# Weighing of history rows moved to ScalarE, item part as a third product, shorter filler

**Profiler page.** The page is one execution under the profiler, slowest core; times in us unless marked ns, Lnnn a source line. Parts: engine busy times, 40 slices in busy tenths (PEclk is TensorE's granted clock), DMA queues, the critical chain, the costliest instruction groups (busy, mean ns, idle before and its releaser), DMA issues.

```text
span 277.3 us, 1493 instructions; the slowest of 8 cores (276.3 to 277.3 us)
## 1 busy us (share of the span) xinstructions
PE 142.9 (52%) x415; PEld 61.2 (22%) x415; DVE 59.9 (22%) x181; ACT 48.2 (17%) x91; POOL 236.1 (85%) x344
## 2 busy tenths in 40 slices
PE   1013662646364562636454563636465372849684
PEld 1001221221212121221212121221322121323361
DVE  3100101202010101202010114255161136302462
ACT  1000101112010101111111105111210120122333
POOL 4989898989898988989898989898988989898950
PEclk9999997557575557575575555665555768686797
DMA  3210101001010101010101000010101010101120
GB/s 89 21 24 20 24 19 22 20 20 22 19 26 19 24 19 24 19 24 20 23 20 23 20 21 22 19 26 19 25 19 24 19 24 20 24 19 23 22 19 1
DMA packets 5761, 6.28 MB, mean 23 GB/s; under 512 B 2764, under 2 KB 2904, under 8 KB 5752
## 3 DMA queue, kind: packets, MB, share of 16 engines
q0 software_dynamic: 5440, 5.58, 10.0%
q1 hardware_dynamic: 312, 0.60, 0.9%
HBM read 6.17 MB, written 0.00 MB: 22 GB/s over the span
## 4 chain that ended last, share of the span: by engine, by line
POOL 84%; issue 10%; DMA 2%; PE 1%; DVE 0%; POOLq 0%; ACT 0%
POOL hist L268 55%; POOL idle L267 27%; POOL items L268 1%; POOL sparse_rows L268 1%; DMA sparse_rows<-sparse_table,idx 1%; DMA raw<-index 1%; POOLq L81 0%; PE ffn L326 0%; DVE low L656 0%; PE sums L337 0%; PE ffn L344 0%; PE turned L330 0%; PE early_bank L344 0%; ACT score L517 0%; PE ffn L346 0%
## 5 line engine op out<-in xcount | busy, mean ns | idle before, releaser
L268 POOL DMA_INDIRECT hist<-table,idx x160 | 152.5, 953 | 26.4 <-issue 26.4
L267 POOL MEMSET idle<- 128x384 uint8 x170 | 74.0, 435 | 3.6 <-DVE idx L534 3.5
L290 PE MATMUL turned<-packed,hist 128*128 128x128 f32 x80 | 22.0, 427 | 70.1 <-DMA hist<-table,idx 70.1
L296 PE MATMUL pre<-hist_t,w_hist 128*80 128x512 f32 (+1 forms) x42 | 39.5, 1042 | 10.9 <-ACT hist_t L437 10.9
L576 DVE TENSOR_TENSOR prod_t<-turned,item_t 128x512 f32<-128x512 f32 (+1 forms) x21 | 14.0, 666 | 142.9 <-ACT hist_t L437 142.9
L298 PE MATMUL pre<-prod_t,packed 128*80 128x512 f32 (+1 forms) x42 | 35.9, 957 | 0.0
L303 PE MATMUL mid<-hidden,packed 80*64 80x256 f32 (+1 forms) x84 | 17.2, 497 | 26.2 <-ACT hidden L440 26.2
L290 PEld LDWEIGHTS turned<-packed,hist 128*128 128x128 f32 x80 | 14.1, 213 | 73.2 <-DMA hist<-table,idx 73.2
L437 ACT COPY hist_t<-turned 128x512 f32<-128x512 f32 (+1 forms) x21 | 11.9, 566 | 102.7 <-PE turned L290 102.7
L440 ACT ACTIVATE hidden<-pre,half_b 80x512 f32<-80x512 f32 (+1 forms) x21 | 13.9, 664 | 83.6 <-DVE pre L582 83.6
L582 DVE TENSOR_TENSOR pre<-pre,item_part 80x512 f32<-80x512 f32 (+1 forms) x21 | 14.1, 670 | 57.6 <-PE pre L298 57.6
(11 more groups left out here) (122 smaller groups left out, 52.8 us busy)
## 6 DMA issues: line engine op xcount, KB each, us to landing
hist<-table,idx POOLq DMA_INDIRECT x160, 2.4
packed<-weights SPq DMA_DIRECT2D x1, 448.0 KB, 4.7
raw<-index SPq DMA_DIRECT2D x1, 127.5 KB, 2.6
sparse_rows<-sparse_table,idx POOLq DMA_INDIRECT x6
items<-table,idx POOLq DMA_INDIRECT x4, 3.4
y<-dense_t SPq DMA_DIRECT2D x2, 1.0 KB
dense_raw<-dense_t SPq DMA_DIRECT2D x1, 8.0 KB
x<-dense_t SPq DMA_DIRECT2D x1, 1.0 KB
```

The costliest lines, as they stand in the source:

```text
L267: nc.gpsimd.memset(idle[:, next(turn_of), :], 0)
L268: gp.indirect_dma_start(rows, None, source, bass.IndirectOffsetOnAxis(ap=column, axis=0)).then_inc(landed, 16)
L290: last = nc.tensor.transpose(turned[:, j * P:(j + 1) * P], hist[:, t, (first + j) * D:(first + j + 1) * D], ident)
L296: nc.tensor.matmul(pre1[0:A1, cols], w1_hist[:, :], hist_t[:, cols], start=True, stop=False)
```

**Starting point.**

- time, median of 3 runs: 279.4 us (278.93 to 279.58)
- the profiled execution's own time: 279.1 us
- its span, slowest core: 277.3 us (all cores 276.3 to 277.3)
- granted TensorE clock, by core: 0.645 to 0.693
- POOL busy: 236.1 us (85%), of which gathers of history 152.5 us (160 x 953 ns)
- PE busy: 142.9 us (52%)
- DVE busy: 59.9 us (22%), of which the weighed adding L625 17.9 us, the item part L582 14.1 us
- ACT busy: 48.2 us (17%)
- chain of waits that ended last: POOL 84%, issue 10%, DMA 2%, PE 1%

**Task.**

```
B, L, D = 2048, 40, 128            # D = 2 tables x 64
mask = seq_inputs[:, :, 0] != 0
seq_embed  = concat(emb_seq[i][seq_inputs[:, :, i]])     # [B, 40, 128]
item_embed = concat(emb_seq[i][item_inputs[:, i]])       # [B, 128]
q = broadcast(item_embed)
info = concat([q, seq_embed, q - seq_embed, q * seq_embed])
h = sigmoid(info @ att_W1 + b1)    # 512 -> 80
h = sigmoid(h @ att_W2 + b2)       # 80 -> 40
logits = where(mask, h @ att_Wf + bf, -2**32 + 1)
att = softmax(logits)
user = einsum('bl,bld->bd', att, seq_embed)
x = batch_norm(concat([user, item_embed, dense, 3 sparse rows]))
y = sigmoid(prelu(prelu(x @ W1 + b1) @ W2 + b2) @ out_W + out_b)
```

**Change tried.**

- ScalarE writes weight x row to a new buffer `weighed`: for tile 0 ten rows at the end of each of steps 11 to 14, for positions 0 to 23 of tile 1 twelve rows at the end of steps 16 and 17.
- VectorE adds each of the two parts with one `tensor_reduce` over the positions: 40 rows after step 15's product, 24 rows ahead of step 18's product. The chains in PSUM and `join_sums` are gone for these two. The third part stays as it was.
- The item part is a third product of each step's layer 1, the first in order and ahead of the wait for the step's copy; `item_part` and VectorE's `add_item` are gone.
- The logits' semaphore is raised by four steps instead of all 21.
- The filler is 320 bytes a partition instead of 384.

```diff
-    PAUSE = 384
+    PAUSE = 320
...
+    LOGITS_OF_PARTS = (FIRST_1 - 1, A_STEP - 1, COUNT - 3, COUNT - 1)
+    SUM_STEPS, SUM_ROWS = 4, L // 4
+    HALF_A = PART_A[1] // 2
...
             def layer1(i):
-                cols = slice(0, STEPS[i][2] * P)
+                t, first, size = STEPS[i]
+                cols = slice(0, size * P)
+                nc.tensor.matmul(pre1[0:A1, cols].rearrange("p (l b) -> p l b", b=P), w1_item[:, :],
+                                 item_t[:, t * P:(t + 1) * P].unsqueeze(1).broadcast_to([P, size, P]), start=True, stop=False)
                 pe.wait_ge(step_copied, i + 1)
-                nc.tensor.matmul(pre1[0:A1, cols], w1_hist[:, :], hist_t[:, cols], start=True, stop=False)
+                nc.tensor.matmul(pre1[0:A1, cols], w1_hist[:, :], hist_t[:, cols], start=False, stop=False)
...
             def tanh1(i):
-                act.wait_ge(item_added, i + 1)
+                act.wait_ge(layer1_done, i + 1)
...
+            def weighed_rows(t, rows, weights):
+                act.wait_ge(weights_ready, weights)
+                for l in rows:
+                    last = nc.scalar.activation(weighed[:, l, :], hist[:, t, l * D:(l + 1) * D], ACT.Copy, scale=weight[:, t, l:l + 1])
+                last.then_inc(rows_weighed, 1)
...
                 tanh2(i)
+                if FIRST_1 < i <= FIRST_1 + SUM_STEPS:
+                    weighed_rows(0, range((i - FIRST_1 - 1) * SUM_ROWS, (i - FIRST_1) * SUM_ROWS), 1)
+                if i == A_STEP:
+                    act.wait_ge(part_ready, 1)
+                    weighed_rows(1, range(0, HALF_A), 2)
                 if i == A_STEP + 1:
                     copy_user(0)
+                    weighed_rows(1, range(HALF_A, PART_A[1]), 2)
...
+            def reduce_rows(k, rows, groups):
+                dve.wait_ge(rows_weighed, groups)
+                nc.vector.tensor_reduce(part_sum[:, k, :], weighed[:, 0:rows, :].rearrange("p l d -> p d l"), AX.X,
+                                        ALU.add).then_inc(part_ready, 1)
...
+                if i == PART_A[2] + 2:
+                    reduce_rows(1, PART_A[1], SUM_STEPS + 2)
                 product(i)
...
-                add_item(i)
...
-                if FIRST_1 < i <= FIRST_1 + SUM_STEPS:
-                    add_rows(0, 0, 0, range((i - FIRST_1 - 1) * SUM_ROWS, (i - FIRST_1) * SUM_ROWS))
-                if i == FIRST_1 + SUM_STEPS:
-                    join_sums(0)
+                if i == FIRST_1 + SUM_STEPS + 1:
+                    reduce_rows(0, L, SUM_STEPS)
+                    dve.wait_ge(sum_step, 1)
                     diagonal(0)
-                if i == PART_A[2]:
-                    dve.wait_ge(weights_ready, 2)
-                    dve.wait_ge(part_ready, 1)
-                    add_rows(1, 1, 0, range(0, 20))
-                if i == PART_A[2] + 1:
-                    add_rows(1, 1, 0, range(20, PART_A[1]))
-                    join_sums(1)
```

More of the change, by code:

```diff
@@ L138, in build @@
         item_t = sb("item_t", [P, ROWS])
-        item_part = sb("item_part", [A1, ROWS])
         hist_t = sb("hist_t", [P, N])
@@ L156, in build @@
         rescaled_sum = sb("rescaled_sum", [P, D])
+        weighed = sb("weighed", [P, L, D])
         extra_rows = sb("extra_rows", [P, EXTRA_SIZE, D])
@@ L208, in build @@
         items_copied = sem("items_copied")
-        item_part_done = sem("item_part_done")
-        item_part_ready = sem("item_part_ready")
         step_turned = sem("step_turned")
@@ L214, in build @@
         layer1_done = sem("layer1_done")
-        item_added = sem("item_added")
         hidden1_ready = sem("hidden1_ready")
@@ L223, in build @@
         sum_step = sem("sum_step")
+        rows_weighed = sem("rows_weighed")
         part_ready = sem("part_ready")
@@ L319, in logits_of @@
                 pe.wait_ge(hidden2_ready, i + 1)
-                last_layer(t, first, size, hidden2).then_inc(logits_done, 1)
+                last = last_layer(t, first, size, hidden2)
+                if i in LOGITS_OF_PARTS:
+                    last.then_inc(logits_done, 1)
             def ffn1(t, c, start=False, stop=False):
@@ L360, in _ @@
             pe.wait_ge(items_copied, 1)
-            nc.tensor.matmul(early[0:A1, ROWS:2 * ROWS], w1_item[:, :], item_t[:, :], start=True, stop=True).then_inc(item_part_done, 1)
             def keep_awake(i, count):
@@ L471, in _ @@
             nc.scalar.copy(item_t[:, :], early[:, 0:ROWS]).then_inc(items_copied, 1)
-            act.wait_ge(item_part_done, 1)
-            nc.scalar.copy(item_part[:, :], early[0:A1, ROWS:2 * ROWS]).then_inc(item_part_ready, 1)
             act.wait_ge(setup_ready, 1)
@@ L578, in by_item @@
                                                item_t[:, t * P:(t + 1) * P].unsqueeze(1).broadcast_to([P, size, P]), ALU.mult)
[L580 to L583, removed]
             def product(i):
@@ L587, in product @@
                 by_item(prod_t, turned, STEPS[i][0], STEPS[i][2]).then_inc(product_ready, 1)
-            def add_item(i):
-                dve.wait_ge(layer1_done, i + 1)
-                plus_item(pre1, STEPS[i][0], STEPS[i][2]).then_inc(item_added, 1)
             softmax_steps = [0]
@@ L665, in activation2 @@
                 split_by_sign(ffn2_done, t, ffn2_out(t), low2[:, cols], low2_ready, y2[0:H2, cols], y2_ready)
-            SUM_STEPS = 4
-            SUM_ROWS = L // SUM_STEPS
-            dve.wait_ge(items_copied, 1)
             for i in range(COUNT):
                 if i == FIRST_1:
-                    maximum(0, 0, 0, L, i)
+                    maximum(0, 0, 0, L, 1)
+                if i == PART_A[2] + 2:
+                    reduce_rows(1, PART_A[1], SUM_STEPS + 2)
                 product(i)
                 if i == PART_B[2]:
-                    maximum(2, 1, PART_B[0], PART_B[1], i)
+                    maximum(2, 1, PART_B[0], PART_B[1], 3)
                 if i == PART_A[2]:
-                    maximum(1, 1, PART_A[0], PART_A[1], i)
-                if i == 0:
-                    dve.wait_ge(item_part_ready, 1)
+                    maximum(1, 1, PART_A[0], PART_A[1], 2)
                 if i == COUNT - 1:
                     add_rows(2, 1, PART_B[0], range(PART_B[0] + 4, PART_B[0] + 6))
-                add_item(i)
                 if i == 12:
@@ L717, in _ @@
                     join_sums(2, (extra_sum,))
-            dve.wait_ge(logits_done, COUNT)
+            dve.wait_ge(logits_done, len(LOGITS_OF_PARTS))
             softmax_settled(nc.vector.copy_predicated(late_logit[:, 2:2 + LATE_SIZE], kept[:, 1, LATE[0]:LATE[1]], logits[:, 1, LATE[0]:LATE[1]]))
```

**Outcome.** Change in run time: -2.2%.

The changed kernel took 273.5 us (median), the kernel before 279.5 us: 6.0 us less, where 6.8 us less was forecast. The ratio is 0.978 (95% interval 0.9765 to 0.9791). Ratios use fast executions alone, and left out as slow were one here (309.97 us), the profiled one of the filler alone at 320 bytes and all six at 256 bytes, which therefore have no ratio.

What follows compares the result with a forecast made beforehand. GpSimd's chain of gather, issue and filler was taken to bound the kernel. From 279.4 us, 7.8 us came off for the shorter fillers and 1.0 us was added for a later end: 272.6 us, range 270.0 to 280.5.

Steps and rivals of the forecast that it cites:

- GpSimd's row of gathers and fillers sets the end: Whole kernel: gather, 0.17 us of issue and filler every 1.55 us bound it, the chain of waits being 84% POOL.
- A filler 53 ns shorter, the gather unchanged: GpSimd's filler: 64 bytes less save 53 ns each, gather staying at 953 ns; 7.8 us over 148 gathers.
- After step 18 the faster gathers gain nothing, so that 148 of the 170 count, and the end slips by 1 us: Last steps: gathers count only up to step 17's landing, 7.8 us; TensorE then ends about 1.0 us later.
- the short steps' item product at 1.06 us: Two short steps near the end: the item product adds up to 1.06 us of TensorE each.
- The second reduction takes 3.2 us: VectorE, ahead of step 18's product: reducing 24 x 128 columns at about 1.05 ns takes 3.2 us.
- The first one: VectorE's reduction of 40 rows after step 15's product, SBUF to SBUF: put at 5.4 us.
- ScalarE's weighed rows: ScalarE's last twelve rows, begun after the user copy: 0.33 us a row, 4 us in all.
- The strongest way to slower: the reductions lock GpSimd out: Reductions of 5.4 and 3.2 us lock GpSimd out of SBUF; fully added about 281 us; slower overall 0.22.
- The other half of that step: GpSimd, alternative way to slower: the shorter filler lengthens the gathers by more than it sheds; slower overall 0.22.

**Why the prediction held in direction and sum, and where a step failed.**

The main cause of the measured 6.0 us is the shorter filler alone. With only the filler set to 320 bytes in the kernel before, the time was 273.4 us (ratio 0.979); with all the rest of the change and the filler at 384 bytes it was 279.2 us (ratio 1.0007, 0.9993 to 1.0021).

- **GpSimd's row of gathers and fillers sets the end.** Right. Taking 17 us off VectorE and putting 18 us on ScalarE and some 3 us on TensorE, with the filler left at 384 bytes, moved nothing: the chain of waits was 84% POOL with them and without them.
- **A filler 53 ns shorter, the gather unchanged.** Right: 435 ns became 381 ns, the gather stayed at 951 to 953 ns, and 170 times 54 ns is 9.2 us. (The forecast's own 53 ns make 9.0 us over all 170 gathers, where it wrote 8.9.) The median core went from 276.8 to 268.0 us, 8.8 us.
- **After step 18 the faster gathers gain nothing, so that 148 of the 170 count, and the end slips by 1 us.** Wrong, and the first step to fail. Of the 22 gathers left out, 16 bring steps 18 to 20 and only the last six the sparse rows, and before the change TensorE still stood waiting for step 20's (core 0):

```profile
260.10 0.44 PE L290 MATMUL turned<-packed,hist 128*128 128x128 f32 x2 [2.45 <-DMA hist<-table,idx]
```

  A wait of 2.45 us can take in an earlier landing, and the added product of step 19 as well. Behind it come only six gathers, worth 0.3 us. The slip in turn took the short steps' item product at 1.06 us, from a row of the kernel before, core 0, in a stretch in which TensorE ran at a granted 0.50, which is 1.2 GHz:

```profile
262.00:264.00 2.00, 2.00 (x9) 1.57 (x8) 0.66 (x3) 0.83 (x4) 1.67 (x4) 0.50 0.07 16
```

  (window, its length, busy time and count of PE, PEld, DVE, ACT and POOL, granted clock, DMA share, GB/s). Core 5 was at 1.00, 2.4 GHz, in the same window of that execution, so that the price held for some cores only. After the change the answering stretch of core 1 was at a granted 1.00 too:

```profile
252.00:254.00 2.00, 2.00 (x13) 1.58 (x14) 1.46 (x5) 1.92 (x7) 1.83 (x3) 1.00 0.21 29
```

  There the item product took 0.59 us (0.43 us until the next product began), and VectorE's adding, 0.43 us, and the waits around it were gone. From step 20's turning to its first tanh passed 2.46 us (251.18 to 253.64) instead of 3.71 us on core 0 before (260.10 to 263.81). TensorE reached the last sparse rows 0.37 us before they landed. So nearly all of the 170 gathers' gain arrived, and no slip. Most of this did not hang on the higher clock: with the filler alone shortened, core 5 stood at a granted 0.50 from 252 to 254 us and still ended at 267.8 us, though TensorE no longer waited for the last rows there. What the item product would have cost at that clock no run shows.
- **The second reduction takes 3.2 us.** Wrong too: 5.36 us for 3072 values a partition, 1.74 ns each, against 1.05 ns that two products of rows side by side had given. The first one took 8.8 us, where 5.4 us had been put, and ScalarE's weighed rows 0.39 us each, where 0.33 us had been put. The reduction reads every value 512 bytes behind the last one. The Trainium skill, "SBUF — State Buffer", section "Door 1: The DMA port swizzle", has SBUF read in lines of 16 bytes, with a penalty for each access that goes to a new line. The 1.74 ns would fit that, but no run here reads the same values side by side, so that the distance is not shown to be the cause. The longer time cost nothing: the slack of the next steps took it up.
- **The strongest way to slower: the reductions lock GpSimd out.** It did not happen: the gathers beside the 5.36 us reduction took 0.95 us each at the usual distance. The Trainium skill, "SBUF — State Buffer", section "Who interferes with whom", says that `tensor_reduce` never contends with GpSimd on trn2; the trace agrees. The other half of that step, that shorter fillers lengthen the gathers, failed as well: even 256 bytes left them at 951 ns.
- **Not foreseen: one core of eight ends 3.6 us behind the median core.** With the gathers 1.50 us apart ScalarE and VectorE of one core take up TensorE's results some 4 us late near the end. This is the price of the denser gathers and not of the rest: it came with the filler alone as well (core 1 at 271.4 us or more, seven at 268), and at 256 bytes two cores were 67 us and more late and the time was 351 us. With the rest of the change and 384 bytes no core was 3 us behind (one was, by 1.6 and 2.1 us, in two of ten executions).

So the forecast of 6.8 us less came close to the measured 6.0 us by luck in part, because two misses were of opposite sign: a slip and a cut in the count of gathers that did not happen (1.0 + 22 times 0.054 = 2.2 us too few), and a late core that was not foreseen (3.6 us too many). On the seven other cores, which gained 8.3 to 9.1 us, it was about 2 us too cautious.

Open stays what holds TensorE's completions back, and whether it is their signals or the ends of the matmuls themselves, since the profile models those ends. The Trainium skill, "DMA: Bandwidth & Descriptors", section "Why a DMA increments its semaphore by 16 and not by 1", says that each of a DMA's 16 engines ends with its own write to the semaphore; whether such writes crowd TensorE's was tried in no run here. Whether the recording of the profile has a part in it was not tried either.

**What to carry to other kernels.**

When one queue's issue sets the end, take the time out of that queue and don't count relief on the others: here 17 us off VectorE gave nothing and 9.2 us off GpSimd gave 6.0 us. Where a filler spaces out many small gathers, step it down slowly and look at every core's span: 384 bytes gave 279 us, 320 bytes 273 us, and 256 bytes 351 us, although seven, then five cores still looked better each time. Even 320 bytes once gave 310 us, with one core at 308.1 us. Before counting gathers out of a sum because a later engine is only just on time, look whether that engine still waits for them further up: here it waited 2.45 us. Take a TensorE price from rows at both clocks, since the cores of one execution differed in it (0.50 on core 0, 1.00 on core 5 in the same stretch).

**What the runs showed of the hardware.**

- With denser indirect DMAs the other engines took up TensorE's work late on some cores, by the profile's records, while a gather kept its 951 ns and ScalarE's first tanh its 0.68 us. On the slowest core at 1.45 us a gather it began after about 69 us, reached 11 us, and was over within about 4 us of the last gather.
- How dense is too dense differs from core to core: at 1.50 us a gather one core of eight (two in some executions) was late, at 1.45 us one core by about 90 us, one by 67 to 82 us and one by 2 to 6 us, five hardly. Which core it is was steady within a job (core 1, then core 3 in the one with most runs) and another in the other jobs (core 5, core 7).
- The mean distance tells more than the shortest: 1.61 and 1.39 us in turn behaved as 1.50 us throughout, in one run on another chip.
- With the rest of the change and the filler at 384 bytes TensorE's granted clock was higher, 0.739 to 0.758 by core against 0.645 to 0.693 before, and the end of the kernel did not move by it. The third product is the only work that the change adds to TensorE, but no run has it alone.
